# Exponential of wide softmax units in two parts, and scalings with two scalars, in an attention and feed-forward layer

### Which function is being tuned?

```python
xn = layernorm(x)
q, k, v = rope(xn @ Wq), rope(xn @ Wk), xn @ Wv
out     = softmax(causal(q @ k.T / 16)) @ v                # per head
geo     = softmax(causal(qp[:, None] * kp[None, :])) @ v   # qp, kp: one number per token and head
out     = out + head_scale * (geo - out)
x = x + out.reshape(T, C) @ Wo + (xn @ ternary(weight).T + bias)
```

### Which lines change?

It has two parts. The score exponential of units with g of 2 or 3 is two instructions, columns 0 to 1023 (banks 0 and 1) and the rest, each with a partial row sum; the next unit's score products wait bank by bank, those into banks 0 and 1 for the first instruction alone, and VectorE's addition covers both partial sums. Every unit's scaling takes two scalars (the reciprocal and the head's factor), and the small product of the two on VectorE is gone.

```diff
+def is_wide(u):
+    return unit(u)[2] >= 2
+WIDE_NO = [len([w for w in range(u) if is_wide(w)]) for u in range(NU)]
+def bank_user(u, b):
+    return max([w for w in range(max(0, u - 16), u) if b in s_banks(w)], default=-1)
...
 # TensorE, scores(u)
-                if S_AFTER[u] >= 0:
-                    pe.wait_ge(a_es, S_AFTER[u] + 1)
...
                 for kt in range(g + 1):
+                    b = b0 // 512 + kt
+                    before = bank_user(u, b)
+                    if before >= 0 and is_wide(before) and b < 2:
+                        pe.wait_ge(a_e1, WIDE_NO[before] + 1)
+                    elif before >= 0:
+                        pe.wait_ge(a_es, before + 1)
...
 # VectorE
                     if qt == 0:
-                        ve.tensor_copy(sm[:, 1:2], sm[:, 3:4]).then_inc(v_sm, 1)
+                        ve.tensor_copy(sm[:, 1:2], sm[:, 5:6]).then_inc(v_sm, 1)
+                    elif is_wide(u):
+                        ve.tensor_tensor(sm[:, 0:2], sm[:, 2:4], sm[:, 4:6], ALU.add).then_inc(v_sm, 1)
                     else:
-                        ve.tensor_tensor(sm[:, 1:2], sm[:, 2:3], sm[:, 3:4], ALU.add).then_inc(v_sm, 1)
+                        ve.tensor_tensor(sm[:, 1:2], sm[:, 3:4], sm[:, 5:6], ALU.add).then_inc(v_sm, 1)
...
                 if join:
-                    ve.wait_ge(v_sm, 3 * u + 1)
-                    ve.reciprocal(sm[:, 4:6], sm[:, 0:2]).then_inc(v_sm, 1)
+                    ve.wait_ge(v_sm, 2 * u + 1)
+                    ve.reciprocal(sm[:, 6:8], sm[:, 0:2]).then_inc(v_sm, 1)
                 if s + 1 < NU:
                     diagonal(s + 1)
                 if join:
-                    ve.wait_ge(v_sm, 3 * u + 2)
-                    ve.tensor_tensor(sm[:, 6:8], sm[:, 4:6], hs2[:, 2 * h:2 * h + 2], ALU.mult
-                                     ).then_inc(v_sm, 1)
-                if join:
-                    ve.wait_ge(v_sm, 3 * u + 3)
-                    ve.tensor_scalar(g_[:, 0:kl], g_[:, 0:kl], sm[:, 7:8], None, ALU.mult).then_inc(v_sc, 1)
-                    ve.tensor_scalar(e[:, 0:kl], e[:, 0:kl], sm[:, 6:7], None, ALU.mult).then_inc(v_sc, 1)
+                    ve.wait_ge(v_sm, 2 * u + 2)
+                    ve.tensor_scalar(g_[:, 0:kl], g_[:, 0:kl], sm[:, 7:8], hs2[:, 2 * h + 1:2 * h + 2],
+                                     ALU.mult, ALU.mult).then_inc(v_sc, 1)
+                    ve.tensor_scalar(e[:, 0:kl], e[:, 0:kl], sm[:, 6:7], hs2[:, 2 * h:2 * h + 1],
+                                     ALU.mult, ALU.mult).then_inc(v_sc, 1)
...
 # ScalarE
-                    ac.activation(es[s % 3][:, 0:kl], ps_s[:, b0:b0 + kl], AF.Exp, bias=nmx[s % 2][:],
-                                  accum_out=sm[:, 0:1]).then_inc(a_es, 1)
+                    if is_wide(s):
+                        ac.activation(es[s % 3][:, 0:1024], ps_s[:, 0:1024], AF.Exp, bias=nmx[s % 2][:],
+                                      accum_out=sm[:, 2:3]).then_inc(a_e1, 1)
+                        ac.activation(es[s % 3][:, 1024:kl], ps_s[:, 1024:kl], AF.Exp, bias=nmx[s % 2][:],
+                                      accum_out=sm[:, 4:5]).then_inc(a_es, 1)
+                    else:
+                        ac.activation(es[s % 3][:, 0:kl], ps_s[:, b0:b0 + kl], AF.Exp, bias=nmx[s % 2][:],
+                                      accum_out=sm[:, 0:1]).then_inc(a_es, 1)
```

More of the change, by code:

```diff
@@ L68, in s_banks @@
     return list(range(g + 1))
-S_AFTER = [max([w for w in range(max(0, u - 8), u) if set(s_banks(w)) & set(s_banks(u))],
-               default=-1) for u in range(NU)]
+def is_wide(u):
[3 more added lines that the diff above has]
+    return max([w for w in range(max(0, u - 16), u) if b in s_banks(w)], default=-1)
 JOBS = []
@@ L384, in build_program @@
         a_es = sem("a_es")
+        a_e1 = sem("a_e1")
         v_turn = sem("v_turn")
@@ L1045, in _ @@
                         ac.activation(e[:, 0:kl - 128], kpb[h % 2][:, 0:kl - 128], AF.Exp, bias=nmg[:, s:s + 1],
-                                      scale=qp[:, s:s + 1], accum_out=sm[:, 2:3])
+                                      scale=qp[:, s:s + 1], accum_out=sm[:, 3:4])
                     ac.activation(e[:, kl - 128:kl], gd[s % 2][:], AF.Exp, bias=nmg[:, s:s + 1],
-                                  accum_out=sm[:, 3:4]).then_inc(a_eg, 1)
+                                  accum_out=sm[:, 5:6]).then_inc(a_eg, 1)
                 if s >= 1 and main_job(s - 1) and main_job(s - 1)[0] == "Q":
```

### What did one profiled run look like?

The page is one execution under the profiler, slowest core; times in us unless marked ns, Lnnn a source line. Parts: engine busy times, 40 slices in busy tenths (PEclk is TensorE's granted clock), DMA queues, the critical chain, the costliest instruction groups (busy, mean ns, idle before and its releaser), DMA issues.

```text
span 1242.2 us, 18460 instructions; the slowest of 8 cores (1211.2 to 1242.2 us)
## 1 busy us (share of the span) xinstructions
PE 1105.3 (89%) x5416; PEld 513.5 (41%) x5416; DVE 755.3 (61%) x1685; ACT 525.5 (42%) x982; POOL 153.3 (12%) x285
## 2 busy tenths in 40 slices
PE   0699998999998989999989999988976589999996
PEld 0355543444444444444444444433432234444442
DVE  1576546787678678788778779759765702112111
ACT  0444423566366466566566566546644500000000
POOL 2000000101101111111111111110111002211111
PEclk9999998888889999999999999989988789999998
DMA  9945112957857986866986886994797397974551
GB/s 178 247 151 176 42 26 72 184 104 148 155 119 159 137 166 140 163 161 135 162 187 126 167 189 137 151 174 107 146 175 111 73 341 168 234 252 136 164 159 68
DMA packets 228258, 189.10 MB, mean 152 GB/s; under 512 B 184504, under 2 KB 184632, under 8 KB 226112
## 3 DMA queue, kind: packets, MB, share of 16 engines
q1 hardware_dynamic: 202144, 108.18, 41.7%
q0 software_dynamic: 26016, 79.74, 26.9%
HBM read 122.83 MB, written 41.98 MB: 133 GB/s over the span
## 4 chain that ended last, share of the span: by engine, by line
PE 71%; DMA 11%; DVE 7%; issue 6%; SPq 3%; ACT 2%; DVEq 0%; ACTq 0%; POOLq 0%; POOL 0%
PE ps_t L617 15%; PE ps_j L617 13%; PE ps_s L740 9%; PE ps_t L717 5%; PE ps_j L740 4%; PE ps_t L740 4%; PE ps_s L699 4%; PE ps_s L700 4%; PE ps_s L617 4%; DMA pt<-es 3%; DMA y_dram<-xy 3%; PE ps_s L603 3%; PE ps_j L717 2%; DMA xt<-X 2%; SPq L436 2%
## 5 line engine op out<-in xcount | busy, mean ns | idle before, releaser
L1057 ACT ACTIVATE es<-ps_s,nmx 128x128 bf16<-128x128 f32 (+15 forms) x128 | 149.1, 1165 | 218.9 <-DVE nmx L941 184.1
L941 DVE TENSOR_REDUCE nmx<-ps_s 128x1 f32<-128x128 f32 (+15 forms) x128 | 164.9, 1289 | 76.0 <-PE ps_s L702 75.9
L1045 ACT ACTIVATE eg<-kpb,nmg,qp 128x128 bf16<-128x128 bf16 (+14 forms) x120 | 148.7, 1239 | 75.4 <-DVE es L957 75.3
L699 PE MATMUL ps_s<-kT,qT 128*128 128x512 bf16 (+2 forms) x320 | 119.7, 374 | 50.5 <-ACT es L1057 48.6
L617 PE MATMUL ps_t<-xnT,qf 128*128 128x512 bf16 x512 | 123.0, 396 | 6.3 <-DMA qf<-tern 6.3
L617 PE MATMUL ps_j<-xnT,qf 128*128 128x512 bf16 x512 | 121.8, 393 | 0.1
L617 PE MATMUL ps_j<-xnT,wq 128*128 128x512 bf16 x480 | 117.3, 401 | 0.0
L700 PE MATMUL ps_s<-kT,qT 128*128 128x512 bf16 (+2 forms) x320 | 116.8, 377 | 0.0
L617 PE MATMUL ps_t<-xnT,wq 128*128 128x512 bf16 x480 | 114.6, 394 | 0.0
L957 DVE TENSOR_TENSOR es<-es,eg 128x128 bf16<-128x128 bf16 (+15 forms) x128 | 92.8, 725 | 13.7 <-DVE es L955 0.5
L968 DVE TENSOR_TENSOR yb<-ps_s,yb 128x512 f32<-128x512 f32 x32 | 20.2, 685 | 121.4 <-PE ps_s L740 116.5
(11 more groups left out here) (161 smaller groups left out, 1612.7 us busy)
## 6 DMA issues: line engine op xcount, KB each, us to landing
xt<-X SPq DMA_DIRECT2D x16, 1024.0 KB, 7.1
wf<-WF POOLq DMA_DIRECT2D x32, 512.0 KB, 6.8
xy<-XT SPq DMA_DIRECT2D x64, 256.0 KB, 4.7
y_dram<-xy POOLq DMA_DIRECT2D x64, 256.0 KB, 4.6
yb<-y_dram SPq DMA_DIRECT2D x64, 256.0 KB, 6.3
OUTT<-yb POOLq DMA_DIRECT2D x64, 256.0 KB, 3.8
wq<-WQ POOLq DMA_DIRECT2D x32, 256.0 KB, 9.4
ao_dram<-ao POOLq DMA_DIRECT2D x64, 128.0 KB, 3.3
```

Source lines behind the costliest of these rows:

```text
L699: pe.matmul(o, q0, kT[:, k0:k0 + w], start=True, stop=False)
L941: ve.reduce_max(nmx[s % 2][:], ps_s[:, b0:b0 + (s % NT + 1) * 128], AX.X, negate=True).then_inc(v_mx, 1)
L1045: ac.activation(e[:, 0:kl - 128], kpb[h % 2][:, 0:kl - 128], AF.Exp, bias=nmg[:, s:s + 1], scale=qp[:, s:s + 1], accum_out=sm[:, 2:3])
L1057: ac.activation(es[s % 3][:, 0:kl], ps_s[:, b0:b0 + kl], AF.Exp, bias=nmx[s % 2][:], accum_out=sm[:, 0:1]).then_inc(a_es, 1)
```

### What were the times without the change?

| | us |
|---|---|
| median of 3 runs | 1229.24 (1221.65 to 1337.32) |
| profiled execution, slowest core (6) | span 1242.2 |
| spans of the eight cores in it | 1211.2 to 1242.2 |
| PE busy | 1105.3 (89%) |
| DVE (VectorE) busy | 755.3 (61%) |
| ACT (ScalarE) busy | 525.5 (42%) |
| 280 to 1000 us: PE / DVE / ACT busy | 644.9 / 548.7 / 410.8 of 720 |
| 280 to 1000 us: granted TensorE clock | 0.93 of full speed |

### What did the forecast say?

The prediction took the loop score, maximum, exponential, next score as the bound, with TensorE busiest but not full and VectorE's other work delaying the maximum. Sum: 1229 - 12 (release) - 6 (VectorE) + 3 (ScalarE cost) = 1214 us, range 1197 to 1230.

### Did it help?

The edit saved 1.5% of the run time.

| | before | after |
|---|---|---|
| median | 1229.24 us, 3 runs | 1209.8 us, 4 runs (1205.39 to 1218.04) |
| ratio | | 0.9854, 95% interval 0.9814 to 0.9895 |
| profiled execution, slowest core (6 in both) | span 1242.2 us | span 1211.0 us, own time 1212.52 us |
| mean of the eight cores' spans in it | 1224.7 us | 1200.6 us |
| mean of the eight cores' granted clock | 0.957 | 0.968 |

The kernel is 1.5% faster: a small gain, but its interval keeps clear of 1.

A forecast was written before the change was run, and what follows sets the result against it.

The forecast's parts named there:

- The prediction's 0.6 us for one stall: TensorE's wait for the previous unit's exponential: release some 0.4 us earlier at 1536 columns, 0.8 at 2048; 0.6 us taken each.
- The release's term: TensorE's waits for the score exponential: 20 of 24 stalls shorten by 0.6 us each, 12 us off the kernel.
- VectorE's term: VectorE per unit: one 0.154 us product and about 0.11 us idle time go; 25 units pass it on, 6 us.
- the sentence that the scalings keep their duration: VectorE's scalings: with two scalars they should keep their duration, since it goes by columns.
- The rival in which the scalings double: VectorE's scalings leave their fast rate, doubling from about 0.5 us: adds 128 us, kernel about 1290; slower by over 2%: 0.07.
- The cost term: ScalarE's second exponential: 0.28 us fixed plus part of a 0.19 us read, 64 times, up to 25 us; 3 charged.

### Why the prediction held for the time and not for its sum

The prediction was 1214 us (1197 to 1230), and 1209.8 us was measured, at a ratio of 0.9854. The time lay in the range, but one term of the sum was wrong, another had its gain in the wrong places, and a third was missing; that the sum came within 5 us is partly luck. A head has 16 query tiles, 0 to 15, and a unit is one tile of one head; TensorE's products for a tile wait for the score exponential of an earlier one (tile 14's for tile 13's).

**The main cause** of the 1.5% is that the score products of the next unit may start when the first two banks are read. With the exponential in two parts and this earlier start, but the old scalings, the kernel took 0.9832 of the time before; with the whole change except the earlier start, 1.0033. At tile 14's stall the products came 0.64 us earlier (1.35 instead of 1.99 us after the exponential began, 1792 columns). The prediction's 0.6 us for one stall, from the exponential's slope by columns, was right for this stall.

**The release's term, 20 stalls of 0.6 us, 12 us**: it missed in how the gain is spread. TensorE's waits fell by 9.7 us (50.0 to 40.3, mean of 8 cores). They lie mostly at three tiles of a head, 0, 10 and 14. Tile 0's are short and vanished (4.4 us of idle time to 0.1 over the kernel, mean of four cores), tile 14's shrank by 6.7 us (24.6 to 17.9), and tile 10's by little (18.2 to 17.0): there the awaited exponential has 1280 columns, of which only 256 come after the release. Against the changed kernel with the old wait, tile 10's idle time fell more (20.1 to 17.4, mean of eight cores), but these stalls vary between heads by as much. With the split only where tiles 14 and 0 wait for it, the ratio was 0.9922; with all the others, 0.9960, with an interval that reaches 1.

**VectorE's term, 6 us** (25 units pass on the 0.26 us that each saves): this step failed, and with it the sentence that the scalings keep their duration. They went from 0.501 to 0.559 us, so of 0.26 us saved per unit about 0.12 us were given back, and the new scalings alone made a kernel of 1.0017 (0.9982 to 1.0052): VectorE's busy time fell by 4.6 us and nothing of it shows in the time. The 0.15 us that were left did reach the stall ahead of tile 14, in most heads (2.95 to 2.81 us; with the early release in both, 2.32 to 2.17), which makes about 1 us of the kernel. Had the scalings kept their duration, the term might have held: the changed kernel with one scalar in each scaling and no small product took 0.9773 (1203.3 us) against 0.9832 (1210.6 us) for the split with the old scalings, though these two intervals overlap. The Trainium skill's page "VectorE: DVE Perf Modes" (section "The perf-mode tier table") has a bf16 scaling of 2048 columns at four elements a cycle, 693 ns. The trace has 754 ns before, 61 ns more than that, and 808 ns after. Both kernels keep the same rate, about 0.26 ns a column between 128 and 2048 columns: at 128 columns the scaling went from 255 to 310 ns, so a second scalar adds a fixed time of about 0.055 us and no time per column. The rival in which the scalings double did not come about.

**The cost term, 3 us**: the whole change with TensorE's old wait measured 1.0033 (0.9998 to 1.0068), 0 to 8 us above the kernel before, so a few us is in line. ScalarE's busy time rose by 14.6 us (525.5 to 540.1), where up to 25 were forecast; how much of it its idle time took up is not settled. At tile 14's stall the two exponentials without the early release cost 0.18 us (2.99 against 2.81 us).

**The missing term, the clock**: between the first and the last row maximum the kernel gained 19.1 us, 12.2 of them TensorE idle time (means of cores 0 to 3). The rest goes with faster matmuls: 63.1 us were at half clock before and 50.9 us after, all of the difference in the stretch that begins with tile 13's maximum, where the idle time went from about 2.95 to 2.16 us for each head. This compares one execution of each kernel. Over eight cores, two kernels with the old wait had 69.0 and 73.2 us at half clock, and two with the early release 56.6 and 53.2, so the clock's part is an estimated 6 to 10 us (half of the difference). The clock was full in that stretch in 10 of 64 cases before and in 29 of 64 after, and over eight kernels the share rises as the stall gets shorter, from 1 of 64 at 2.99 us to 31 of 64 at 2.05 us. Stretches of one core with the same 2.95 us of idle time took 6.12 us at full clock and 7.66 us at 0.78; after the change they took 5.96 to 6.15 us in seven heads of the same core. At full clock VectorE's own queue ends that stretch, 0.65 us after the last product in one such stretch, so TensorE's earlier start leaves room for slow products. The Trainium skill's page "TensorE: Matmul & The Clock Gate" (section "What's actually happening") says that the array's clock is either 1.2 or 2.4 GHz and follows how busy it was; the traces agree with two levels in the ratio of 1 to 2, with 128x512 matmuls 0.22 us apart at full clock and 0.43 us apart later in the same stretch, after a stall of 2.16 us. The link from a shorter stall to a full clock is read from the traces of kernels that differ in other ways too; no run varied the clock by itself.

### What carries over to other kernels?

Before an early release is priced, list the stalls that it shortens by their place in the loop: here 16 of the 64 split units gave about half of the gain (0.8% of 1.5). A stall of TensorE costs its idle time and the slow matmuls after it (idle time fell by 12.2 us and the attention stage by 19.1), so both belong in the sum. A cut on another engine counts only where TensorE waits for that engine: 0.15 us less per unit on VectorE shortened one stall of each head by 0.14 us and gave nothing that the time shows. Fusing a small product into a wide operation has a price of its own, which has to be set against the instruction saved.

### What did the runs show of the hardware?

- A VectorE scaling of bf16 with two per-partition scalars took 53 to 60 ns more than with one, at 128 columns (255 to 310 ns) as at 2048 (754 to 808 ns).
- The same TensorE stall of 2.95 us was followed by a full clock in one head and by a half clock in others (PEclk 1.00 and 0.78 over the stretch). Over eight cores and eight heads the clock was full in 10 of 64 such stretches where the stall was mostly 2.95 us, and in 29 of 64 where it was mostly 2.17 us.
- A ScalarE exponential of 1024 columns from PSUM took 1.11 us, and its accumulator read 0.19 us, of which 0.1 us overlapped it; cutting one in two cost 14.6 us of ScalarE over 64 units, 0.23 us each.
